# A gated graph recurrence and a selective scan on one core: the order of work in the opening

### What is the reference?

```python
def _layernorm(x, axis=-1, eps=1e-05):
    m = jnp.mean(x, axis=axis, keepdims=True)
    v = jnp.var(x, axis=axis, keepdims=True)
    return (x - m) / jnp.sqrt(v + eps)

# B, N, D, T = 64, 128, 256, 3; in_mat = out_mat = adj (128 x 128)
def _L0_gnn_ref(x, in_mat, out_mat, ...):
    h = x
    for _ in range(T):
        a_in = jnp.einsum('nm,bmd->bnd', in_mat, h)
        a_out = jnp.einsum('nm,bmd->bnd', out_mat, h)
        av = jnp.concatenate([a_in, a_out], axis=-1)
        z = jax.nn.sigmoid(_lin(av, w3_w, w3_b) + _lin(h, u3_w, u3_b))
        r = jax.nn.sigmoid(_lin(av, w4_w, w4_b) + _lin(h, u3_w, u3_b))
        hv = jnp.tanh(_lin(av, w5_w, w5_b) + _lin(r * h, u5_w, u5_b))
        h = (1.0 - z) * h + z * hv
    return h

# D_MODEL 512, D_STATE 16, D_CONV 4, D_INNER 1024, DT_RANK 32
def _mamba(x, W_in, conv_w, conv_b, W_xproj, W_dt, b_dt, A_log, Dp, W_out):
    xz = jnp.einsum('bld,ed->ble', x, W_in)
    u, z = jnp.split(xz, 2, axis=-1)
    u_pad = jnp.pad(u, ((0, 0), (D_CONV - 1, 0), (0, 0)))
    u = sum((u_pad[:, k:k + u.shape[1], :] * conv_w[:, k] for k in range(D_CONV))) + conv_b
    u = jax.nn.silu(u)
    dbc = jnp.einsum('bld,ed->ble', u, W_xproj)
    dt, B_ssm, C_ssm = jnp.split(dbc, [DT_RANK, DT_RANK + D_STATE], axis=-1)
    delta = jax.nn.softplus(jnp.einsum('blr,dr->bld', dt, W_dt) + b_dt)
    A = -jnp.exp(A_log)
    def step(h, ins):
        d_t, B_t, C_t, u_t = ins
        dA = jnp.exp(d_t[..., None] * A)
        h = dA * h + (d_t * u_t)[..., None] * B_t[:, None, :]
        y_t = jnp.einsum('bds,bs->bd', h, C_t)
        return (h, y_t)
    ...
    y = y.transpose(1, 0, 2) + u * Dp
    y = y * jax.nn.silu(z)
    return jnp.einsum('bld,ed->ble', y, W_out)

def _L0_ffn_ref(x, ...):
    h = jnp.einsum('bli,oi->blo', x, W_fc1) + b_fc1
    h = _mamba(h, ...)
    return jnp.einsum('bld,od->blo', h, W_fc2) + b_fc2

x = x + _L0_gnn_ref(_layernorm(x), adj, adj, ...)      # x: 64 x 128 x 256, float32
x = x + _L0_ffn_ref(_layernorm(x), ...)
```

### What does the change do?

The single table of places becomes three: FIRST for group 0, SECOND for group 1, and STEADY, with the values of before, for all the others. The fusing gets a table of its own over the two opening bodies (half steps 0 to 127). The bias product goes to half step 2, into a bank of its own; two of the four units of the output weights move from the second body into the first. The units write three of the four banks of `dA`, which the scan does not use yet, and a unit waits for the copy of the third unit before it. The diagonals and the splitting have places of their own too. The matrix products and the vector operations are the same ones, in number and shape.

```diff
-ACT_SQUARES = 3
-ACT_NORM = 7
-PE_T0 = 8
-ACT_T0 = 10
-PE_A = (11, 27, 44)
-ACT_A = (11, 28, 43)
-PE_ZG = (13, 28, 45)
-ACT_ZG = (13, 32, 47)
-PE_R = (18, 32, 49)
-ACT_R = (17, 33, 49)
-DVE_R = (17, 34, 51)
-PE_HV = (19, 35, 54)
-ACT_HV = (20, 38, 54)
-DVE_DIFF = (20, 38, 54)
-DVE_GATED = (21, 38, 54)
-DVE_H = (23, 40, 54)
-PE_T = (25, 41, 57)
-ACT_T = (25, 42)
-ACT_X1 = 57
-POOL_RSTD = (4, 57)
-ACT_NORM2 = 59
-PE_TURN2 = 61
-ACT_TURN2 = 63
-
-
-
-PE_U = (0, 4, 18, 25)
-ACT_U = (2, 7, 17, 26)
-PE_TAPS = (1, 10, 20, 27)
-ACT_UT = (3, 12, 24, 31)
-DVE_U = (4, 14, 23, 31)
-PE_X = 34
-ACT_X = 36
-PE_DT = (36, 39, 43, 44)
-ACT_DT = (40, 41, 42, 47)
-ACT_EXP = (42, 45, 47, 49)
-ACT_LN = 51
-POOL_DELTA = (52, 53, 55, 56)
-POOL_DU = (53, 55, 56, 58)
-DVE_CAP = (54, 61)
-PE_Z = (50, 56, 60, 61)
-ACT_ZT = (52, 56, 62, 63)
-DVE_Z = (52, 56, 61, 62)
-
-
-PE_OUT = (6, 7, 9, 11, 13, 16, 17, 19)
-ACT_ADD = 22
-DVE_Y = (24, 41, 51, 69)
...
+class Places(NamedTuple):
...
...
+STEADY = Places(
+    act_squares=3,
...
+    dve_y=(24, 41, 51, 69))

...
+FIRST = STEADY._replace(
+    act_squares=0,
+    act_norm=0,
+    pe_t0=0,
+    act_t0=9,
+    pe_a=(0, 16, 39),
+    act_a=(13, 32, 43),
+    pe_zg=(0, 30, 40),
+    act_zg=(14, 32, 47),
+    pe_r=(2, 30, 44),
+    act_r=(21, 35, 47),
+    dve_r=(2, 16, 43),
+    pe_hv=(5, 32, 49),
+    act_hv=(23, 36, 53),
+    dve_diff=(7, 19, 55),
+    dve_gated=(9, 19, 59),
+    dve_h=(9, 34, 60),
+    pe_t=(13, 38, 52),
+    act_t=(29, 37),
+    act_x1=59,
+    pool_rstd=(14, 50),
+    act_norm2=59,
+    pe_turn2=63,
+    act_turn2=61,
+    pe_u=(0, 12, 23, 28),
+    act_u=(4, 8, 25, 32),
+    pe_taps=(0, 16, 26, 30),
+    act_ut=(6, 14, 27, 33),
+    dve_u=(0, 6, 17, 21),
+    pe_x=34,
+    act_x=34,
+    pe_dt=(35, 38, 41, 45),
+    act_dt=(35, 41, 43, 47),
+    act_exp=(43, 45, 46, 50),
+    act_ln=52,
+    pool_delta=(11, 27, 34, 44),
+    pool_du=(22, 30, 44, 48),
+    dve_cap=(32, 45),
+    pe_z=(50, 55, 57, 59),
+    act_zt=(52, 55, 57, 60),
+    dve_z=(25, 44, 52, 58))
+SECOND = STEADY._replace(
+    act_squares=3,
+    act_norm=5,
+    pe_t0=9,
+    act_t0=5,
+    pe_a=(10, 28, 44),
+    act_a=(8, 30, 45),
+    pe_zg=(15, 29, 49),
+    act_zg=(10, 33, 48),
+    pe_r=(19, 31, 50),
+    act_r=(15, 34, 52),
+    dve_r=(12, 22, 25),
+    pe_hv=(25, 35, 51),
+    act_hv=(26, 38, 54),
+    dve_diff=(12, 22, 25),
+    dve_gated=(16, 23, 28),
+    dve_h=(17, 24, 34),
+    pe_t=(27, 39, 56),
+    act_t=(29, 40),
+    act_x1=57,
+    pool_rstd=(4, 56),
+    act_norm2=60,
+    pe_turn2=62,
+    act_turn2=62,
+    pe_u=(2, 7, 18, 24),
+    act_u=(1, 8, 19, 25),
+    pe_taps=(6, 9, 19, 25),
+    act_ut=(4, 11, 21, 29),
+    dve_u=(5, 13, 21, 31),
+    pe_x=32,
+    act_x=37,
+    pe_dt=(38, 39, 42, 46),
+    act_dt=(39, 41, 44, 48),
+    act_exp=(40, 44, 47, 49),
+    act_ln=52,
+    pool_delta=(51, 52, 54, 56),
+    pool_du=(51, 56, 57, 58),
+    dve_cap=(56, 61),
+    pe_z=(49, 53, 55, 60),
+    act_zt=(51, 54, 56, 58),
+    dve_z=(52, 54, 55, 62))
+
+
+def places(g):
+    return (FIRST, SECOND)[g.n] if g.n < 2 else STEADY
+
+
+
+
+PE_WIN = (8, 27, 31, 37, 39, 44, 50, 53)
+ACT_WIN = (24, 33, 43, 45, 50, 57, 59, 64)
+PE_CU = 2
+ACT_CU = 57
+DVE_CU = 60
+PE_WF = (55, 63, 101, 103)
+ACT_WF = (65, 76, 109, 118)
+ACT_CB = (30, 43)
+DVE_CB = (11, 39)
+DVE_DIAG = (3, 4, 12, 13, 14, 16, 40, 54)
+
...
         body(*(stage_group(j, h, lag) for lag in range(4)), **kind)
-    one(0, 0, fuse="win")
-    one(0, 1, fuse="wf")
+    one(0, 0, opening=0)
+    one(0, 1, opening=1)
     for i in range(2, G + 3):
...
         N_SPLIT = 1 + N_CB + N_CU
 
-
-        AT_WIN = [at[k] // 2 for k in range(ROUNDS)
-                  for at in (PE_A, PE_ZG, PE_R, PE_HV, PE_T)][3:3 + N_WIN] + [PE_HV[2] // 2]
-        AT_WF = [18 + i for i in range(N_WF)]
-        AT_SPLIT = (1, 2)
-        AT_DIAG = 2
-
-        def win_bank(use):
-            bank = pb[:, :, :] if use % 2 == 0 else yp[:, 0, :, :]
-            return bank.rearrange("p a w -> p (a w)")
+        scan_banks = dA[:, :, :, :].rearrange("p a r w -> p (a r w)").rearrange("p (k n) -> p k n", k=4)
+        cu_bank = scan_banks[:, 3, :]
+
+        def fuse_bank(use):
+            return scan_banks[:, use % 3, :]
 
         def wf_bank(use):
-            return yp[:, use % 2, :, :]
+            return fuse_bank(N_WIN + use).rearrange("p (a w) -> p a w", a=2)
...
             def fused_win(use):
                 pe.wait_ge(s_raw, N_RAW)
 
-                wait(pe, s_kept, use - 1)
-                o = win_bank(use)
-                if use < N_WIN:
-                    f, n = divmod(use, 2 * DI // 512)
-                    for k in range(M4):
-                        last = mm(o, fc1_raw[:, k, f * P:(f + 1) * P], win_raw[k][:, n * 512:(n + 1) * 512],
-                                  start=(k == 0), stop=(k == M4 - 1))
-                else:
-
-                    for k in range(M4):
-                        for n in range(N_CU):
-                            last = mm(o[term(n), :], col("bfc1", k), win_raw[k][:, n * 512:(n + 1) * 512],
-                                      start=(k == 0), stop=(k == M4 - 1), skip_group_check=True)
+                wait(pe, s_kept, use - 2)
+                f, n = divmod(use, 2 * DI // 512)
+                for k in range(M4):
+                    last = mm(fuse_bank(use), fc1_raw[:, k, f * P:(f + 1) * P], win_raw[k][:, n * 512:(n + 1) * 512],
+                              start=(k == 0), stop=(k == M4 - 1))
                 last.then_inc(s_fused, 1)
+
+            def fused_cu():
+                pe.wait_ge(s_raw, N_RAW)
+
+                for k in range(M4):
+                    for n in range(N_CU):
+                        last = mm(cu_bank[term(n), :], col("bfc1", k), win_raw[k][:, n * 512:(n + 1) * 512],
+                                  start=(k == 0), stop=(k == M4 - 1), skip_group_check=True)
+                last.then_inc(s_cu, 1)
 
             def fused_wf(use):
                 pe.wait_ge(s_raw_out, N_RAW_OUT)
-                wait(pe, s_kept, N_WIN + use - 1)
+                pe.wait_ge(s_kept, N_WIN + use - 2)
                 for i in range(2):
                     c = 2 * use + i
                     for k in range(M4):
                         last = mm(wf_bank(use)[:, i, :], wout_raw[:, k, c * P:(c + 1) * P], fc2_raw[:, k, :],
                                   start=(i == 0 and k == 0), stop=(k == M4 - 1), skip_group_check=True)
-                last.then_inc(s_fused, 1)
-
-            def gates(w, t, first, final):
+                last.then_inc(s_wf, 1)
+
...
             def half_step(gn, pr, tl, h):
+                if pr:
+                    gnn(pr, h + 2 * STEPS)
                 if gn:
                     gnn(gn, h)
                 if pr:
                     u_proj(pr, h)
-                for part in range(len(PE_OUT)):
-                    if tl and h == PE_OUT[part]:
-                        out_part(tl, part)
+                if tl:
+                    for part, at in enumerate(places(tl).pe_out):
+                        if h == at:
+                            out_part(tl, part)
                 if pr:
                     proj(pr, h)
...
             def win_kept(use):
                 act.wait_ge(s_fused, use + 1)
                 f, n = divmod(use, 2 * DI // 512)
-                fn(win[:, f, n * 512:(n + 1) * 512], win_bank(use), ACT.Copy).then_inc(s_kept, 1)
+                fn(win[:, f, n * 512:(n + 1) * 512], fuse_bank(use), ACT.Copy).then_inc(s_kept, 1)
 
             def wf_kept(use):
-                act.wait_ge(s_fused, N_WIN + 1 + use + 1)
+                act.wait_ge(s_wf, use + 1)
                 fn(wf[:, 2 * use:2 * use + 2, :], wf_bank(use), ACT.Copy, scale=0.25).then_inc(s_kept, 1)
 
             def split_cb(n):
                 fn(mid0[0:1, :], rest[0:1, :], ACT.Copy).then_inc(s_mid, 1)
 
             def split_cu():
-                act.wait_ge(s_fused, N_WIN + 1)
+                act.wait_ge(s_cu, 1)
                 for n in range(N_CU):
-                    fn(cub[term(n), n * 512:(n + 1) * 512], win_bank(N_WIN)[term(n), :], ACT.Copy).then_inc(s_hi, 1)
+                    fn(cub[term(n), n * 512:(n + 1) * 512], cu_bank[term(n), :], ACT.Copy).then_inc(s_hi, 1)
                 for n in range(N_CU):
                     act.wait_ge(s_rest, 1 + N_CB + n + 1)
                     act.wait_ge(s_lo, 1 + N_CB)
                 last.then_inc(normed, 1)
...
+            def fuse(h):
+                if h in ACT_CB:
+                    split_cb(ACT_CB.index(h))
+                if h in ACT_WIN:
+                    win_kept(ACT_WIN.index(h))
+                if h == ACT_CU:
+                    split_cu()
+                if h in ACT_WF:
+                    wf_kept(ACT_WF.index(h))
+
+            def body(gn, pr, sc, tl, opening=None):
                 for n in range(STEPS):
-                    half_step(gn, pr, tl, 2 * n)
-                    if sc and n < STEPS - 1:
```

(230 more changed lines are left out.)

145 lines of the change are left out of this document (78 added, 67 removed).

### What does the profiler show before the change?

The page is one execution under the profiler, slowest core; times in us unless marked ns, Lnnn a source line. Parts: engine busy times, 40 slices in busy tenths (PEclk is TensorE's granted clock), DMA queues, the critical chain, the costliest instruction groups (busy, mean ns, idle before and its releaser), DMA issues.

```text
span 3950.6 us, 60223 instructions
## 1 busy us (share of the span) xinstructions
PE 3469.3 (88%) x21344; PEld 2430.4 (62%) x21344; DVE 3536.1 (90%) x2565; ACT 2864.7 (73%) x6883; POOL 3633.2 (92%) x1739
## 2 busy tenths in 40 slices
PE   6888888998888999888999988899988889988864
PEld 4666666666666666666666666666666666666532
DVE  2179999999999999999999999999999999999997
ACT  2377777777778777777777777877777777777764
POOL 0089999999999999999999999999999999999997
PEclk9999999999999999999999999999999999999976
DMA  3044444343444344444434444434444443444441
GB/s 107 14 113 104 100 116 111 96 116 97 113 110 116 88 109 116 104 103 113 114 92 117 102 107 110 116 93 104 115 105 106 110 114 97 110 103 106 113 115 51
DMA packets 404303, 409.32 MB, mean 104 GB/s; under 512 B 42238, under 2 KB 390655, under 8 KB 403489
## 3 DMA queue, kind: packets, MB, share of 16 engines
q1 hardware_dynamic: 404000, 405.48, 40.6%
HBM read 320.38 MB, written 76.55 MB: 100 GB/s over the span
## 4 chain that ended last, share of the span: by engine, by line
PE 42%; DVE 19%; POOL 19%; issue 10%; ACT 9%; DMA 1%; SPq 0%; DVEq 0%; POOLq 0%; ACTq 0%
POOL dbu L1123 12%; PE gb L511 12%; DVE dA L1046 9%; PE pb L606 6%; PE yp L683 6%; PE yp L669 5%; POOL hs L1143 4%; DVE hs L1046 4%; PE pb L579 4%; DVE hc L1056 3%; ACT dA L899 3%; PE pb L629 2%; POOL delta L1129 1%; PE gb L536 1%; POOL du L1134 1%
## 5 line engine op out<-in xcount | busy, mean ns | idle before, releaser
L1123 POOL TENSOR_TENSOR dbu<-du,bc 128x1024 f32<-128x1024 f32 x1024 | 2409.5, 2375 | 96.2 <-DVE hs L1046 65.4
L899 ACT ACTIVATE dA<-d,par 128x256 f32<-128x256 f32 x4096 | 1704.0, 466 | 252.2 <-DVE hc L1056 210.4
L1046 DVE TENSOR_TENSOR_SCAN dA<-dA,dbu 128x1024 f32<-128x1024 f32 x640 | 1464.7, 2289 | 102.1 <-ACT dA L899 94.6
L1143 POOL TENSOR_TENSOR hs<-hs,bc 128x1024 f32<-128x1024 f32 x384 | 911.4, 2373 | 4.6 <-DVE hs L1046 4.6
L1046 DVE TENSOR_TENSOR_SCAN hs<-dA,dbu 128x1024 f32<-128x1024 f32 x384 | 872.0, 2278 | 5.5 <-POOL dbu L1123 2.3
L1056 DVE TENSOR_TENSOR hc<-dA,bc 128x1024 f32<-128x1024 f32 x640 | 780.8, 1220 | 38.3 <-PE yp L669 24.8
L606 PE MATMUL pb<-u_sb,cw 128*128 128x256 f32 (+3 forms) x2048 | 477.6, 379 | 35.9 <-ACT u_sb L850 35.9
L579 PE MATMUL pb<-xnT,win 128*128 128x256 f32 x1536 | 398.1, 389 | 75.0 <-DVE u L1022 44.0
L606 PEld LDWEIGHTS pb<-u_sb,cw 128*128 128x128 f32 x2048 | 373.0, 190 | 117.9 <-ACT u_sb L850 49.6
L669 PE MATMUL yp<-hc,ksum 128*32 128x256 f32 x5120 | 409.1, 398 | 12.9 <-DVE hc L1056 12.7
L579 PEld LDWEIGHTS pb<-xnT,win 128*128 128x128 f32 x1536 | 270.6, 193 | 154.3 <-DVE u L1022 59.4
(11 more groups left out here) (147 smaller groups left out, 4719.0 us busy)
## 6 DMA issues: line engine op xcount, KB each, us to landing
du<-du_rows SPq DMA_DIRECT2D x1024, 128.0 KB, 3.2
d<-d_rows SPq DMA_DIRECT2D x1024, 128.0 KB, 2.8
bc<-bc_rows SPq DMA_DIRECT2D x256, 128.0 KB, 3.0
d_rows<-delta SPq DMA_DIRECT2D x32, 768.0 KB, 3.8
du_rows<-du SPq DMA_DIRECT2D x32, 768.0 KB, 6.6
xin<-in_x SPq DMA_DIRECT2D x32, 256.0 KB, 7.1
x1b<-x SPq DMA_DIRECT2D x32, 256.0 KB, 2.3
du_rows<-du SPq DMA_DIRECT2D x32, 256.0 KB, 2.1
```

What stands on the lines that cost most here:

```text
L899: last = fn(dA[:, n % 2, r, :], d4[:, qt % 2, c % CQ * R + r, :], ACT.Exp, scale=col("alog", n * R + r))
L1046: nc.vector.tensor_tensor_scan(dst, a, dbu[:, dbu_slot(g, n), :, :].rearrange("p s w -> p (s w)"), 0.0, ALU.mult, ALU.add).then_inc(scanne ...
L1123: tt(dbu[:, dbu_slot(g, n), :, :], du4[:, qt % 2, c % CQ * R:c % CQ * R + R, :], bc[:, g.par, 0, q, :].unsqueeze(1).to_broadcast([P, R, W] ...
L1143: tt(h, h, bc[:, g.par, 1, q, :].unsqueeze(1).to_broadcast([P, R, W]), ALU.mult).then_inc(hs_done, 1)
```

### How long did it take before?

| | before |
|---|---|
| median of three runs | 3954.48 us (3952.43 to 3955.88) |
| profiled execution, own time | 3952.7 us |
| its span in the profile | 3950.6 us |
| granted TensorE clock, mean | 0.957 |
| GpSimd busy | 3633.2 us (92%) |
| VectorE busy | 3536.1 us (90%) |
| TensorE busy | 3469.3 us (88%) |
| ScalarE busy | 2864.7 us (73%) |

### What happened to the run time?

The kernel now needs 0.58% less time.

| | before | after |
|---|---|---|
| median | 3955.18 us (four runs) | 3932.22 us (3930.1 to 3933.79, four runs) |
| ratio, 95% interval | | 0.9942 (0.9925 to 0.996) |
| span of the profiled execution | 3950.6 us | 3931.5 us |

The account below looks back on a forecast made before the run. GpSimd and VectorE bound the loop, TensorE's in-order queue the opening before the first scan. The terms 7 + 7.1 - 3.6 + 2 + 1 gave about 14 us, hence 3940.5 us, range 3929 to 3950.

Parts of the forecast that it names:

- The groups' reordering is worth some 1 us: Before the first scan: the rest of the reordering, beyond the moved fusing pieces, was claimed to be worth some 1 us.
- 7 us in the first body: one unit, 3.44 us, and the bias product, 3.59 us: Recurrence of group 0: 8 fusing pieces instead of 9 ahead of the last turn, splitting at once; about 7 us sooner.
- The output weights: 7.1 us less, 3.6 us for the unit ahead of the first projection, 2 us from the clock: Second group's time: two of four pieces leave, 7.1 us less; one costs about 3.6 us, full clock returns about 2.
- The earlier start passes to the end whole: Main loop: full from its start, so the whole earlier start, about 14 us, reaches the kernel's end.
- The way to the other side: ScalarE's and VectorE's in-order queues stall, group 1's recurrence reaches the loop late; about 3964 us, chance 0.04 slower by over 0.2%.

### Why the time fell by more than the forecast

The kernel took 3932.22 us instead of 3955.18, 22.96 us less, and the forecast was 3940.5 us (3929 to 3950), 14 us less. The direction, the place (only the opening, before the first scan) and the range held; the sum came out too small: two steps were mis-sized and one gain was left out.

**The main cause.** TensorE's queue and the short chains around it before the first scan hold less, and the first scan starts at 197.58 us instead of 223.52. Four moves share this gain, each found by undoing it alone: the output weights' units taken partly into the idle time of the first body (8.69 us of the first scan), the new places of group 0's projections and of group 1 (8.29 us), the splitting of the convolution bias taken from between the squares and the normalising of the first rows (6.61 us), two units of the input weights' fusing put behind the last gate product (3.36 us). With the bias product's 0.63 us they add up to 27.58 us, against 25.94 us for the whole change; at the fourth group in the loop the same five parts add up to 21.99 us of a lead of 22.32. In the medians of the times they add up to only 10.95 us of 22.96, which stays unexplained, so the shares hold for the first scan alone.

**"The groups' reordering is worth some 1 us."** This step failed most. With the projections of group 0 and all of group 1 back at the steady places the first scan came at 205.87 us, 8.29 us later. In the second body, before the scan, only two groups run, and the steady order has no product to fill a wait of TensorE for a copy, a gate or a VectorE product: 1.41, 0.69, 0.93, 0.97 and 0.93 us between the first projection and the x product. The new order has another product ready in most of them: all waits of this stretch together fall from 5.87 to 2.12 us, and the stretch shrinks from 46.70 to 42.13 us. The five waits could be read in the kernel before, on TensorE's timeline, and a queue with such waits is not a full one:

```profile
127.56 1.13 PE L579 MATMUL pb<-xnT,win 128*128 128x256 f32 x4 [1.41 <-DVE u L1022]
...
135.95 1.99 PE L511 MATMUL gb<-a_sb,w3s 128*128 128x256 f32 x8 [0.69 <-ACT a_sb L813]
...
140.60 1.99 PE L511 MATMUL gb<-a_sb,w 128*128 128x256 f32 x8 [0.93 <-ACT tz L796]
...
153.04 1.13 PE L579 MATMUL pb<-xnT,win 128*128 128x256 f32 x4 [0.97 <-DVE u L1022]
...
164.23 1.99 PE L511 MATMUL gb<-a_sb,w 128*128 128x256 f32 x8 [0.93 <-ACT tz L796]
```

Another 3.30 us lie behind the last dt product, where the order of the softplus, the capping and the last z products changed; these were not tried one by one.

**The start, left out.** The forecast said that the bound in the opening is TensorE's queue, and had no term for ScalarE's and VectorE's splitting of the convolution bias, which stood between the squares and the normalising of group 0. Put back alone, it moved the first turn from 23.63 to 27.38 us and the first scan by 6.61 us. Of these, 3.75 us are the later first turn; the rest is TensorE running slower, 1.20 us in the first products and 1.5 us behind the last dt product, and need not come back in another kernel. The diagonals, which moved too, were not tried alone.

**"7 us in the first body: one unit, 3.44 us, and the bias product, 3.59 us."** The total of this step was about right by luck: both of its terms were wrong. Between the first and the second turn the kernel gained 8.36 us. But the early place of the bias product is not what gave 3.59 us of it: with that product behind the last gate product again, and all else as changed, the splitting of the bias row started 0.64 us later and the first scan 0.63 us. What counts is how much fusing work stands ahead of the splitting, which takes 13.33 us to the second turn in either kernel (102.15 to 115.49 us before, 89.91 to 103.24 us after) and leaves TensorE free. Before, eight units and the bias product stood ahead of it; now six units and the bias product do, so two units left and not one. With the last two units ahead again, the second turn came 5.05 us later. The other 3.3 us of this stretch were not undone alone; read from the timelines, TensorE's waits between the first turn and the last gate product fell from 7.72 to 5.60 us, with the new order of the recurrence of group 0.

**"The output weights: 7.1 us less, 3.6 us for the unit ahead of the first projection, 2 us from the clock."** This makes 5.5 us; with all four units back in the second body the first scan came 8.69 us later. The 7.1 us held (26.16 us instead of 19.36 from the x product to the last dt product, 6.8 us). The clock's share was mis-sized. With the four units in the second body, TensorE idles 5.95 us before the second turn, the first projection's four products take 2.07 us instead of 1.03, and the convolution's eight behind them 3.74 instead of 1.98; the granted clock between 100 and 130 us is 0.77 instead of 0.94. So the first projection starts 2.92 us sooner and the x product still 1.30 us later: the slow products cost 4.22 us, where the forecast had 2. With the 6.8 us and 0.59 us behind the last dt product this makes the 8.69 us. These two levels, 2.07 and 1.03 us for the same products, are the 1.2 and 2.4 GHz of the engine. The Trainium skill, "TensorE: Matmul & The Clock Gate", section "Part 1: The HAM clock gate (the "warmup" mystery)", says that the slow state is the default and that activity lifts it; the trace agrees, with the two durations above and the idle time ahead of the slow ones.

**"The earlier start passes to the end whole."** Nearly. Of 25.94 us at the first scan 22.32 are left at the fourth group; the rest goes in the third and fourth body, where GpSimd idles 1.78 us before the first delta of group 1, and 0.67 and 2.45 us near 340 us for VectorE's scans. With only group 1's projections at the steady places the 1.78 us vanished, the lead at the fourth group was 25.60 us and the time 3926.97 us; but with only the bias product late the lead was 25.60 us as well and the time 3929.66 us. The loss is therefore no fixed price of one of the new places; whether TensorE's clock or a wait sets it stays open. Of the lead in the loop, about 2.7 us more went behind the 25th group in the profiled pair of executions.

**The way to the other side.** Stalls of ScalarE and VectorE at the new places (3964 us) did not come: TensorE's only wait for the copy of a fused unit in the opening is 1.94 us, ahead of the second z product, where the kernel waits for all copies.

### What carries over to other kernels?

In an opening, where the steady pipeline is not yet full, a dependent chain's small waits are on the path: list the idle times of the pacing engine there and count each as a gain that a better order may have (here such waits fell from 5.87 to 2.12 us in one stretch, and the stretch became 4.57 us shorter). When work is moved out of a chain, ask what stands ahead of the next stretch in which the engine is free anyway, not where each piece went: a piece that only changed its place ahead of that stretch gave 0.6 us here, within the scatter. Undo the parts one by one and read the start of the first loop step in the trace beside the time: it resolves effects of a few microseconds that times with a scatter of 3 to 7 us don't. It does not replace the time, in which the same parts need not add up.

### What did the runs show of the hardware?

In these runs slow TensorE products stood behind a gap of the engine, but the same gap was not always followed by them. In the changed kernel the output unit behind the second turn took 5.09 us, in the kernel with two units ahead 3.62 us, though TensorE idled 2.50 and 2.53 us just before the turn. In the second case the slow products had come earlier, behind a gap of 3.09 us (the product of `xin` took 2.08 us instead of 1.02). Behind the last dt product TensorE waited 1.94 us in the changed kernel, in the one with the bias product late and in the one with the splits of the convolution bias at the start. The second four products behind it took 1.03 us in the first and 1.92 us in the other two; the granted clock of these 5 us was 1.00 in the first and 0.66 in the other two, and the way from the last dt product to the first scan took 28.72 us instead of 27.22. The two kernels with the slow products ran on another chip than the other four of the experiments, so a difference of the chips is not excluded here. A term of about 1.5 us came and went between kernels with the same operations and the same wait at this place, and a sum of such terms is no more exact than that.
